# A graph layer on one core: the h part of the gates made in the edge phase, node tiles over four windows, x loads on SyncE's queue

## The chip, the cores and the metric

One core of one Trainium2 chip runs the whole program. The metric is device microseconds of that core for one launch. Engines: TensorE (PE; its weight loads are PEld), VectorE (DVE), ScalarE (ACT), GpSimd (POOL) and SyncE (SP, which here only issues DMAs).

## The reference, cut to what matters

There are 6,250 nodes with 256 features and 200,000 edges, sorted by destination. A graph layer is followed by a feed-forward part for the upper half of the nodes:

```python
x0 = layernorm(x)                      # per node
h = (x0 - mean) * rsqrt(var + EPS) * gamma + beta      # per feature, over all nodes
feat_in, feat_out = h @ W_in + b_in, h @ W_out + b_out
a_in  = segment_sum(feat_in[src] * iw, dst)
a_out = segment_sum(feat_out[dst] * ow, src)
xi = concat(a_in, a_out) @ W_x2i + b_x2i               # 512 -> 512
hh = h @ W_h2h                                         # 256 -> 512
gate = sigmoid(xi[:, :256] + hh[:, :256]); new = tanh(xi[:, 256:] + hh[:, 256:])
x = x + new + gate * (h - new)
x = x + ffn(layernorm(x))              # router weight, top half of the nodes, 256 -> 1024 -> 256
```

## The kernel before, in words

All matrix products on the features are float32. The work goes through four stages.

**Prologue.** ACT issues the DMAs of the edge lists (lines 644 to 652), the parameters (655 to 660) and x (664 to 666). SP meanwhile clears a table of 257 MB in DRAM, 40 slots of 6.4 MB (`clear`, line 433): the first 8 without a wait, the others as octets of windows are finished. DVE waits for all 15 edge DMAs (line 830) and then makes keys (`prepare(0)`).

**Edge windows.** 392 windows of 512 edges (`for w in range(NW)` on PE, ACT and DVE). For each window PE spreads one row of keys to all partitions (line 1298), ACT copies it from PSUM to `key_b` (682), DVE compares it four times, 128 x 512 each (983), and PE sums repeated keys with 16 small matmuls (1310). PE's order in window w is: spread w, sums of w-1 (which wait for DVE's comparisons of w-1), then a piece of node work. So whatever PE does as node work stands ahead of the spread of w+1. POOL scatters the results by indirect DMAs (581), at its own pace and far behind. The node work is hidden in the windows by number: statistics, centring and the squares of the normalised x (w 24 to 90), and from `NODE_AT` = 92 on the 49 node tiles of 128 nodes, one every two windows: in the first PE transposes h (1318, 1319), in the second `features` makes 256 + 256 columns with two calls (1326, 1327). ACT copies the transposed tile (689) and the out half (696) and stores both, `hT_table` and `fo_table` (705, 708); DVE adds the bias to the in half (1048). After the tiles, 52 windows from `SIGN_AT` = 196 on each have a Sign on ACT (742) that counts rows, and from `BASE_AT` on four small steps make the base nodes of the rows.

**Dense phase.** PE multiplies the table with the features, 13 groups of 25 chunks. SP loads the chunks.

**Node phase.** 25 batches of two node tiles. PE forms z in a PSUM bank for each tile with seven calls of 128 x 512: the bias (1464), two for h W_h2h from the reloaded transposed h (1466), two each for a_in and a_out (1468, 1470). ACT takes tanh out of PSUM (802, 803). DVE blends, normalises and makes the router's sum (1148 to 1170); POOL adds new + x (599), takes the power -1/2 (614) and adds the base rows (607). Two batches of PSUM banks are used in turn; PE's batch b waits for ACT's gates of b-2. Then come the search for the threshold, the lists and the feed-forward part.

Of the kernel before, what the change touches and what calls it, by code (L numbers as in the profile page):

```python
# [5 lines left out]
P = 128  # L6
# [3 lines left out]
def gnn_ffn(nc, x, src, dst, iw, ow, gamma, beta, w_in, b_in, w_out, b_out, w_x2i, b_x2i, w_h2h,  # L10
# [21 lines left out]
    WC = 4  # L32
# [35 lines left out]
    hT_table = nc.dram_tensor("hT_table", [NPAD, D], f32, kind="Internal").ap()  # L68
    xn_table = nc.dram_tensor("xn_table", [NPAD, D], f32, kind="Internal").ap()

    with ExitStack() as ctx:
# [48 lines left out]
        key_b = [first.take(WE) for _ in range(2)]  # L120
# [7 lines left out]
        SB = 4  # L128
        sq = [first.take(D) for _ in range(SB)]
        HB = 4  # L130
        hT = [first.take(D).rearrange("p (k n) -> p k n", k=2) for _ in range(HB)]
        fo_stage = [first.take(D) for _ in range(HB)]
        stats = first.take(NB * 6).rearrange("p (t s) -> p t s", t=NB)
# [13 lines left out]
        diag = first.take(WC * P).rearrange("p (c n) -> p c n", c=WC)  # L147
        row_no = first.take(SLOTS)
# [31 lines left out]
        pick_key = keep.take(HW // 2).bitcast(f16)  # L180

# [40 lines left out]
        wh = weights.take(2 * 2 * D).rearrange("p (k n) -> p k n", k=2)  # L222
        weights2 = Cut(idx_t, NT)
        bx_b = weights2.take(2 * D).bitcast(f32)
# [25 lines left out]
        hT_t = [pair(post) for _ in range(2)]  # L250
# [114 lines left out]
        hT_in = [sem(f"hT_in{i}") for i in range(2)]  # L365
# [45 lines left out]
        NODE_AT = 92  # L411
        SIGN_AT = NODE_AT + 2 * NB + 6
        BASE_AT = SIGN_AT + SLOTS + 4
        CLEAR_AIN_AT = BASE_AT + 40
# [10 lines left out]
        def _(sp):  # L425
# [55 lines left out]
            sp.dma_start(wh, w_h2h.rearrange("(k p) n -> p k n", p=P)).then_inc(post_w, 16)  # L481
            sp.dma_start(bx_b, b_x2i.partition_broadcast(P)).then_inc(post_w, 16)
# [5 lines left out]
            for b in range(BATCHES):  # L488
                t, n, s = BT * b, in_batch[b], b % 2
                if b >= 2:  # L490
                    sp.wait_ge(gate_psum, b - 1)
                sp.dma_start(hT_t[s][:, 0:n, :], hT_table[t * P:(t + n) * P, :].rearrange(
                    "(i p) d -> p i d", p=P)).then_inc(hT_in[s], 16)
# [147 lines left out]
        def _(act):  # L641
# [12 lines left out]
            with nc.allow_non_contiguous_dma(reason="parameters"):  # L654
                act.dma_start(w_io[:, :, 0:D], w_in.rearrange("(k p) n -> p k n", p=P)).then_inc(params_in, 16)
                act.dma_start(w_io[:, :, D:2 * D], w_out.rearrange("(k p) n -> p k n", p=P)).then_inc(params_in, 16)
# [4 lines left out]

            act.wait_ge(x_pad, 1)
            whole = x[0:(NB - 1) * P, :].rearrange("(t p) d -> p t d", p=P)
            act.dma_start(node_h[:, 0:XH, :], whole[:, 0:XH, :]).then_inc(x_in[0], 16)
            act.dma_start(node_h[:, XH:NB - 1, :], whole[:, XH:NB - 1, :]).then_inc(x_in[1], 16)  # L665
            act.dma_start(node_h[0:LAST, NB - 1, :], x[(NB - 1) * P:NODES, :]).then_inc(x_in[1], 16)
            act.dma_start(fo_table[NPAD:NPAD + P, :], zero[:, 0:D]).then_inc(fo_pad_saved, 16)
# [10 lines left out]
            def keep_keys(w):  # L678
                act.wait_ge(key_row, w + 1)
                if w >= 2:  # L680
                    act.wait_ge(m_done, w - 1)
                nc.scalar.activation(key_b[w % 2], banks[6 + w % 2][:, :], ACT.Copy).then_inc(key_sb, 1)  # L682

            def transposed(t):
                act.wait_ge(hT_psum, t + 1)
                if t >= HB:
                    act.wait_ge(feat_psum, t - HB + 1)
                    act.wait_ge(node_saved[t % HB], 32 * (t // HB))
# [3 lines left out]
            def f_out_rows(t):  # L692
# [3 lines left out]
                nc.scalar.activation(fo_stage[t % HB], banks[2 + t % 2][:, D:2 * D], ACT.Copy).then_inc(fo_ready, 1)  # L696

            def store_node(t):
# [5 lines left out]
                act.wait_ge(hT_ready, t + 1)  # L704
                act.dma_start(hT_table[t * P:(t + 1) * P, :],
# [4 lines left out]
            for w in range(NW):  # L710
# [20 lines left out]
                if at % 2 == 0 and 0 <= at // 2 < NB:  # L731
                    transposed(at // 2)
# [821 lines left out]
```

## Time and profile before

| what | us |
|---|---|
| median of 3 runs (4344.32 to 4356.34) | 4355.14 |
| the profiled execution | 4351.96 |
| its span in the trace | 4350.2 |

The span falls into the prologue (to 97 us, the first key copy), the windows (to about 1100), the dense phase (to 3759), the node phase (3759 to 4076) and the rest. Over the whole span PE is busy 87%, DVE 31%, ACT 18% and POOL 42%, but each stage has its own limit, so it is read stage by stage. The granted clock (PEclk) is given as a share of 2.4 GHz; 0.50 is the level of 1.2 GHz.

### The profile page before, as it was taken

How to read it: one execution, taken by the hardware profiler on the slowest of the kernel's cores; microseconds unless marked ns; L12 is line 12 of the kernel's file. 1: busy time of each engine (PE TensorE's matmuls, PEld its weight loads, DVE VectorE, ACT ScalarE, POOL GpSimd, SP SyncE). 2: the span in 40 equal slices, each digit the busy share in tenths (PEclk: the TensorE clock that was granted, in tenths of full speed). 3: DMA queues.
4: the chain of work that ended last, by engine and by line, in shares of the span. 5: the costliest groups of instructions: out<-in, count | busy, mean ns of one | idle time of the engine just before them, and what ended most of it. 6: DMA issues, size and time to landing. Idle time of an engine off the chain costs nothing.

```text
span 4350.2 us, 55759 instructions
## 1 busy us (share of the span) xinstructions
PE 3763.7 (87%) x21986; PEld 2903.8 (67%) x21986; DVE 1340.2 (31%) x3116; ACT 767.7 (18%) x1515; POOL 1844.9 (42%) x1794
## 2 busy tenths in 40 slices
PE   1357766555899999999999999999999999899598
PEld 0234333222788888888888888888888888644356
DVE  3797667999101011010101010101011010155611
ACT  0133223523111111111111111111111111111011
POOL 1587777787777777777770000000000000033132
PEclk7567776555899999999999999999999999999789
DMA  9609889995439495944445334434343433333111
GB/s 346 227 2 320 301 294 313 340 330 182 137 122 361 153 358 170 325 127 136 127 137 123 129 127 130 131 121 140 127 132 124 132 128 128 116 109 109 45 40 20
DMA packets 515326, 752.87 MB, mean 173 GB/s; under 512 B 63563, under 2 KB 351809, under 8 KB 515065
## 3 DMA queue, kind: packets, MB, share of 16 engines
q1 hardware_dynamic: 367276, 621.16, 43.2%
q10 hardware_dynamic: 92620, 119.95, 8.0%
q0 software_dynamic: 55168, 8.19, 1.9%
q8 instruction: 174, 2.85, 0.3%
q14 instruction: 88, 0.71, 0.0%
HBM read 378.16 MB, written 371.01 MB: 172 GB/s over the span
## 4 chain that ended last, share of the span: by engine, by line
PE 74%; DVE 12%; issue 7%; POOL 2%; ACT 2%; ACTq 1%; DMA 1%; SPq 0%; DVEq 0%; POOLq 0%
PE bank L1429 27%; PE bank L1441 25%; DVE work L983 8%; PE bank L1421 7%; PE bank L1513 2%; PE bank L1310 2%; PE bank L1531 2%; ACT work L682 2%; PE bank L1327 2%; PE bank L1326 2%; PE bank L1298 1%; POOL fin L599 1%; POOL fin L607 1%; DMA work<-edge_table 1%; ACTq L665 1%
## 5 line engine op out<-in xcount | busy, mean ns | idle before, releaser
L581 POOL DMA_INDIRECT edge_table<-payload,index x1568 | 1665.0, 1062 | 578.8 <-issue 475.1
L1429 PE MATMUL bank<-work 128*128 128x256 f32 (+1 forms) x5200 | 1224.2, 386 | 0.0
L1441 PE MATMUL bank<-fin,work 128*128 128x256 f32 x5096 | 1152.1, 379 | 0.0
L1429 PEld LDWEIGHTS bank<-work 128*128 128x128 f32 x5200 | 948.1, 190 | 178.2
L1441 PEld LDWEIGHTS bank<-fin,work 128*128 128x128 f32 x5096 | 965.0, 190 | 146.5 <-issue 6.2
L1119 DVE TENSOR_TENSOR aout<-aout,bank 128x512 f32<-128x512 f32 x300 | 203.0, 677 | 2147.0 <-PE bank L1429 2147.0
L773 ACT ACTIVATE work<-bank 128x512 f32<-128x512 f32 x637 | 346.8, 596 | 2167.4 <-PE bank L1421 2160.4
L983 DVE TENSOR_SCALAR work<-work,aout 128x512 bf16<-128x512 f32 x1568 | 647.3, 483 | 60.5 <-ACT work L682 59.8
L585 POOL MEMSET fin<- 128x2 f32 x1 | 0.1, 101 | 1469.6 <-DVE work L1129 1469.6
L1310 PEld LDWEIGHTS bank<-aout,work 128*128 128x128 bf16 x6272 | 200.7, 103 | 556.4 <-DVE work L983 513.8
L1310 PE MATMUL bank<-aout,work 128*128 128x6 bf16 (+1 forms) x6272 | 227.2, 168 | 350.1 <-DVE work L983 349.8
L1421 PEld LDWEIGHTS bank<-work 128*128 128x128 f32 x2548 | 352.8, 205 | 18.4 <-DMA work<-edge_table 5.6
L1421 PE MATMUL bank<-work 128*128 128x128 f32 x2548 | 353.9, 282 | 4.4 <-DMA work<-edge_table 4.4
L682 ACT ACTIVATE work<-bank 128x512 f32<-128x512 f32 x392 | 234.8, 599 | 619.2 <-PE bank L1298 617.2
L1298 PE MATMUL bank<-aout 128*128 128x512 f16 x392 | 210.0, 536 | 67.2 <-DVE aout L975 67.2
L599 POOL TENSOR_TENSOR fin<-fin 128x512 f32<-128x512 f32 (+1 forms) x25 | 42.8, 1711 | 162.7 <-ACT fin L803 162.7
L1298 PEld LDWEIGHTS bank<-aout 128*128 128x128 f16 x392 | 42.9, 110 | 93.8 <-DVE aout L975 68.7
L1466 PE MATMUL bank<-payload,fin 128*128 128x512 f32 x196 | 93.8, 601 | 0.0
L636 POOL DMA_INDIRECT out_dram<-work,fin x25 | 38.8, 1553 | 128.4 <-DVE work L1263 74.3
L1468 PE MATMUL bank<-payload,ain 128*128 128x512 f32 x196 | 92.1, 592 | 0.0
L1470 PE MATMUL bank<-payload,aout 128*128 128x512 f32 x196 | 92.1, 592 | 0.0
L1513 PE MATMUL bank<-ain,work 128*128 128x512 f32 (+1 forms) x224 | 90.6, 561 | 0.8 <-DVE ain L1247 0.8
(233 smaller groups left out, 1841.8 us busy)
## 6 DMA issues: line engine op xcount, KB each, us to landing
work<-edge_table SPq DMA_DIRECT2D x312, 1024.0 KB
edge_table<-work SPq DMA_DIRECT2D x40, 6272.0 KB
edge_table<-work ACTq DMA_DIRECT2D x3, 25088.0 KB, 109.8
edge_table<-payload,index POOLq DMA_INDIRECT x1568
work<-feat_out_table SPq DMA_DIRECT2D x52, 128.0 KB
work<-edge_table SPq DMA_DIRECT2D x13, 512.0 KB
feat_out_table<-work ACTq DMA_DIRECT2D x50, 128.0 KB, 17.0
h_table<-ain ACTq DMA_DIRECT2D x7, 896.0 KB, 12.6
```

The costliest lines, as they stand in the source:

```text
L581: pool.indirect_dma_start(table, bass.IndirectOffsetOnAxis(index[:, t:t + 1], 0), payload[:, t, :], None).then_inc(landed[w % 2][u], 16)
L682: nc.scalar.activation(key_b[w % 2], banks[6 + w % 2][:, :], ACT.Copy).then_inc(key_sb, 1)
L773: nc.scalar.activation(t_iw[g % 2], banks[g % 2][:, :], ACT.Copy).then_inc(tt_ready, 1)
L983: ins = nc.vector.tensor_scalar(same_M[w % 2][:, u, :], key_b[w % 2], key_c[:, t:t + 1], None, ALU.is_equal)
L1119: nc.vector.tensor_tensor(a, a, b, ALU.add).then_inc(aout_added, 1)
L1298: mm(banks[6 + w % 2][:, :], pick_key[:, w % HW:w % HW + 1].to_broadcast([P, P]), key16[:, w // HW, :], start=True, stop=True).then_inc(ke ...
L1310: ins = mm(banks[4 + o % 2][:, at:at + n], same_M[w % 2][:, u, P * x2:P * (x2 + 1)], pieces_1[:, w * U + u, 0:n], start=u == 0, stop=u == ...
L1421: ins = tr(banks[(g + b) % 2][:, i * P:(i + 1) * P], t[:, i, b * P:(b + 1) * P, 0], ident)
L1429: ins = mm(banks[2 + k % 2][:, f * D:f * D + nb * P], f_rows[:, i, f * P:(f + 1) * P], t[:, i, 0:nb * P, 1], start=i == 0, stop=i == SG - 1)
L1441: ins = mm(banks[4 + i // 2][:, i % 2 * D:(i % 2 + 1) * D], t_iw[(g + b) % 2][:, i * P:(i + 1) * P], f_in[:, ch * CB + b, :], start=False, ...
L1466: mm(z, hT_t[s][:, i, k * P:(k + 1) * P], wh[:, k, :], start=False, stop=False)
L1513: ins = mm(banks[4 + k % 2][:, 0:n * P], w1_s[:, kk, c * P:(c + 1) * P], picked_T[:, 4 * g:4 * g + n, kk * P:(kk + 1) * P], start=kk == 0, ...
```

## The change

It has three parts that go together.

1. The four DMAs that ACT issued after the parameters (x, and one pad) are issued by SP. SP now waits for the edge lists first, clears slot 0, loads x, and clears the other slots.
2. The node tiles stand four windows apart instead of two: transposes in the first, `features` in the third, and a new `h_part` in the fourth, which makes h W_h2h + b_x2i with three calls of 128 x 512 (the bias through one row of ones). ACT copies the result to `z_stage` and stores it in `z_table` (two DMAs a tile as before, the new one of 256 KB where the old had 128 KB). The `hT_table` is gone. The row counts (Sign) and base steps move ahead of the tiles, to windows 26 to 85. `features` and `h_part` have one PSUM bank each where `features` had two; the key rows have three buffers in SBUF where they had two.
3. In the node phase PE makes four calls a tile instead of seven. SP loads two tiles of z (512 KB) in place of two of transposed h (256 KB). DVE adds z to the PSUM bank and writes `gates` (two instructions a batch, 128 x 512), one batch ahead of the blend, and ACT takes tanh in place, with two instructions a batch instead of four. PE's batch b waits for DVE's adds of b-2.

```diff
-        NODE_AT = 92
-        SIGN_AT = NODE_AT + 2 * NB + 6
+        NODE_AT, NODE_EVERY = 92, 4
+        SIGN_AT = 26
...
-            for s in range(RING):
+            sp.wait_ge(edges_in, 16 * 15)
+            clear(0)
+            sp.wait_ge(x_pad, 1)
+            whole = x[0:(NB - 1) * P, :].rearrange("(t p) d -> p t d", p=P)
+            sp.dma_start(node_h[:, 0:XH, :], whole[:, 0:XH, :]).then_inc(x_in[0], 16)
+            sp.dma_start(node_h[:, XH:NB - 1, :], whole[:, XH:NB - 1, :]).then_inc(x_in[1], 16)
+            sp.dma_start(node_h[0:LAST, NB - 1, :], x[(NB - 1) * P:NODES, :]).then_inc(x_in[1], 16)
+            sp.dma_start(fo_table[NPAD:NPAD + P, :], zero[:, 0:D]).then_inc(fo_pad_saved, 16)
+            for s in range(1, RING):
...
             def keep_keys(w):
                 act.wait_ge(key_row, w + 1)
-                if w >= 2:
-                    act.wait_ge(m_done, w - 1)
-                nc.scalar.activation(key_b[w % 2], banks[6 + w % 2][:, :], ACT.Copy).then_inc(key_sb, 1)
+                if w >= KB:
+                    act.wait_ge(m_done, w - KB + 1)
+                nc.scalar.activation(key_b[w % KB], banks[6 + w % 2][:, :], ACT.Copy).then_inc(key_sb, 1)
...
+            def h_part(t):
+                act.wait_ge(z_psum, t + 1)
+                if t >= 2:
+                    act.wait_ge(node_saved[(t - 2) % HB], 32 * ((t - 2) // HB + 1))
+                nc.scalar.activation(z_stage[t % 2], banks[3][:, :], ACT.Copy).then_inc(z_ready, 1)
+
+            def store_h_part(t):
+                act.wait_ge(z_ready, t + 1)
+                act.dma_start(z_table[t * P:(t + 1) * P, :], z_stage[t % 2]).then_inc(node_saved[t % HB], 16)
...
+                t, step = (w - NODE_AT) // NODE_EVERY, (w - NODE_AT) % NODE_EVERY
+                if step == 0 and 0 <= t < NB:
+                    transposed(t)
+                if step == 0 and 0 <= t - 1 < NB:
+                    f_out_rows(t - 1)
+                if step == 1 and 0 <= t - 1 < NB:
+                    store_node(t - 1)
+                    h_part(t - 1)
+                if step == 2 and 0 <= t - 1 < NB:
+                    store_h_part(t - 1)
...
-                for i in range(n):
-                    z = banks[2 * s + i]
-                    nc.scalar.activation(gates[s][:, i, 0:D], z[:, 0:D], ACT.Tanh, scale=0.5)
-                    ins = nc.scalar.activation(gates[s][:, i, D:2 * D], z[:, D:2 * D], ACT.Tanh)
-                ins.then_inc(gate_out, 1)
+                act.wait_ge(gate_in, b + 1)
+                nc.scalar.activation(gates[s][:, 0:n, 0:D], gates[s][:, 0:n, 0:D], ACT.Tanh, scale=0.5)
+                nc.scalar.activation(gates[s][:, 0:n, D:2 * D], gates[s][:, 0:n, D:2 * D], ACT.Tanh).then_inc(gate_out, 1)
...
+            def add_h_part(b):
+                s = b % 2
+                v.wait_ge(gate_psum, b + 1)
+                v.wait_ge(z_in[s], 16 * (b // 2 + 1))
+                if b >= 2:
+                    v.wait_ge(newx_ready, b - 1)
+                    v.wait_ge(wsum_done, b - 1)
+                for i in range(in_batch[b]):
+                    ins = nc.vector.tensor_tensor(gates[s][:, i, :], banks[2 * s + i][:, :], z_t[s][:, i, :], ALU.add)
+                ins.then_inc(gate_in, 1)
+
+            add_h_part(0)
             for b in range(BATCHES):
                 n, t, s = in_batch[b], BT * b, b % 2
+                if b + 1 < BATCHES:
+                    add_h_part(b + 1)
                 v.wait_ge(gate_out, b + 1)
...
+            def h_part(t):
+                if t:
+                    pe.wait_ge(z_ready, t)
+                mm(banks[3][:, :], ones[0:1, :], bx_r, start=True, stop=False)
+                mm(banks[3][:, :], hT[t % HB][:, 0, :], wh[:, 0, :], start=False, stop=False)
+                mm(banks[3][:, :], hT[t % HB][:, 1, :], wh[:, 1, :], start=False, stop=True).then_inc(z_psum, 1)
...
-                at = w - NODE_AT
-                if 0 <= at // 2 < NB:
-                    if at % 2 == 0:
-                        h_transposes(at // 2)
-                    else:
-                        features(at // 2)
+                t, step = (w - NODE_AT) // NODE_EVERY, (w - NODE_AT) % NODE_EVERY
+                if 0 <= t < NB and step == 0:
+                    h_transposes(t)
+                if 0 <= t < NB and step == 2:
+                    features(t)
+                if 0 <= t < NB and step == 3:
+                    h_part(t)
...
-                    mm(z, ident[:, 0:1].to_broadcast([P, P]), bx_b, start=True, stop=False)
                     for k in range(2):
-                        mm(z, hT_t[s][:, i, k * P:(k + 1) * P], wh[:, k, :], start=False, stop=False)
-                    for k in range(2):
-                        mm(z, a_in[:, k, t * P:(t + 1) * P], wx[:, k, :], start=False, stop=False)
+                        mm(z, a_in[:, k, t * P:(t + 1) * P], wx[:, k, :], start=k == 0, stop=False)
```

On PE, a node tile of the windows. Before, the two calls of `features` (1326, 1327) are followed by a spread (1298) and the sums of one window (1310), and then by the next tile's transposes:

```order
L1326 MATMUL bank<-work 128x512
L1327 MATMUL bank<-work 128x512
L1298 MATMUL bank<-aout 128x512
L1310 MATMUL bank<-aout,work 128x6 x4
L1310 MATMUL bank<-aout,work 128x7
L1310 MATMUL bank<-aout,work 128x6 x3
L1310 MATMUL bank<-aout,work 128x7 x2
L1310 MATMUL bank<-aout,work 128x6 x2
L1310 MATMUL bank<-aout,work 128x7 x3
L1310 MATMUL bank<-aout,work 128x6
L1318 MATMUL bank<-work,ain 128x128
L1319 MATMUL bank<-work,ain 128x128
```

Now the spread is line 1322, the sums are 1334, the second call of `features` is 1351, and 1356 to 1358 are `h_part`:

```order
L1351 MATMUL bank<-work 128x512
L1322 MATMUL bank<-aout 128x512
L1334 MATMUL bank<-aout,work 128x6 x4
L1334 MATMUL bank<-aout,work 128x7
L1334 MATMUL bank<-aout,work 128x6 x3
L1334 MATMUL bank<-aout,work 128x7 x2
L1334 MATMUL bank<-aout,work 128x6 x2
L1334 MATMUL bank<-aout,work 128x7 x3
L1334 MATMUL bank<-aout,work 128x6
L1356 MATMUL bank<-work 128x512
L1357 MATMUL bank<-aout,work 128x512
L1358 MATMUL bank<-aout,work 128x512
```

Five calls of 128 x 512 stand within two windows where there were two; two windows without node work follow, the first of them but for the transposes.

On ACT, one node tile. Before (682 is the key copy, 689 the transposed tile, 696 the out half):

```order
L682 ACTIVATE work<-bank 128x512
L689 ACTIVATE work<-bank 128x256
L696 ACTIVATE work<-bank 128x256
L682 ACTIVATE work<-bank 128x512
L705 DMA hT_table<-work 128x256
L708 DMA feat_out_table<-work 128x256
```

Now (689 is the key copy, 695 the transposed tile, 702 the out half, 717 the new copy):

```order
L689 ACTIVATE work<-bank 128x512 x2
L695 ACTIVATE work<-bank 128x256
L702 ACTIVATE work<-bank 128x256
L689 ACTIVATE work<-bank 128x512
L711 DMA feat_out_table<-work 128x256
L717 ACTIVATE work<-bank 128x512
L689 ACTIVATE work<-bank 128x512
L721 DMA z_table<-work 128x512
```

One copy of 128 x 512 is new, between two key copies.

On DVE, one batch of the node phase. Before:

```order
L1148 TENSOR_TENSOR fin<-fin 128x512
L1150 SCALAR_TENSOR_TENSOR fin<-fin 128x512
L1152 SCALAR_TENSOR_TENSOR fin<-fin 128x512
L1155 BN_STATS fin<-fin 128x6 x2
L1158 BN_AGGR fin<-fin 128x2 x2
L1160 TENSOR_SCALAR fin<-fin 128x2
L1165 TENSOR_SCALAR fin<-fin 128x256 x2
L1170 SCALAR_TENSOR_TENSOR fin<-fin,index 128x256 x2
```

Now (1159 is the add of the h part of the next batch):

```order
L1159 TENSOR_TENSOR fin<-bank,fin 128x512 x2
L1172 TENSOR_TENSOR fin<-fin 128x512
L1174 SCALAR_TENSOR_TENSOR fin<-fin 128x512
L1176 SCALAR_TENSOR_TENSOR fin<-fin 128x512
L1179 BN_STATS fin<-fin 128x6 x2
L1182 BN_AGGR fin<-fin 128x2 x2
L1184 TENSOR_SCALAR fin<-fin 128x2
L1189 TENSOR_SCALAR fin<-fin 128x256 x2
L1194 SCALAR_TENSOR_TENSOR fin<-fin,index 128x256 x2
```

Two adds stand ahead of the blend of the batch before them.

## Rows read from the trace of the kernel before

**Rows 1.** Busy time in two stretches: PE, PEld, DVE, ACT, POOL, clock, DMA share, GB/s.

```profile
900.00:1000.00 100.00, 51.04 (x847) 26.35 (x848) 94.15 (x218) 29.32 (x49) 82.02 (x60) 0.50 0.96 324
3900.00:4000.00 100.00, 100.00 (x235) 44.27 (x234) 54.76 (x118) 9.71 (x32) 33.28 (x25) 1.00 0.35 105
```

**Rows 2.** Timeline of the prologue: start, us, engine, line, instruction, [idle before <-releaser].

```profile
3.15 0.45 ACTq L644 DMA_DIRECT2D fin<-dst_dram  x1
19.52 0.84 ACTq L652 DMA_DIRECT2D fin<-dst_dram  x1
26.34 0.17 DVE L832 TENSOR_TENSOR fin<-fin 128x4 f32<-128x4 int32 x1 [26.34 <-DMA fin<-dst_dram]
35.30 26.38 ACTq L665 DMA_DIRECT2D ain<-x_dram  x1
87.66 0.43 DVE L967 CAST fin<-aout 128x512 int32<-128x512 f32 x1 [31.56 <-ACT payload L674]
```

**Rows 3.** The key copy (line 682) by stretches: ACT busy, copies, clock, DMA share, GB/s.

```profile
386.00:897.40 511.40, 117.60 (x196) 0.66 0.94 313
925.00:1090.00 165.00, 55.68 (x94) 0.50 0.68 228
```

**Rows 4.** Timeline of ACT in the windows that square x.

```profile
328.12 0.60 ACT L682 ACTIVATE work<-bank 128x512 f32<-128x512 f32 x1 [0.17 <-PE bank L1298]
330.29 0.60 ACT L682 ACTIVATE work<-bank 128x512 f32<-128x512 f32 x1 [0.17 <-PE bank L1298]
```

**Rows 5.** Timeline of one node tile, PE and DVE.

```profile
553.65 0.38 PE L1298 MATMUL bank<-aout 128*128 128x512 f16 x1
553.83 3.25 DVE L983 TENSOR_SCALAR work<-work,aout 128x512 bf16<-128x512 f32 x8 [0.42 <-ACT work L682]
555.56 0.56 PE L1310 MATMUL bank<-aout,work 128*128 128x6 bf16 x16 [1.53 <-DVE work L983]
555.98 1.87 PE L1326 MATMUL bank<-work 128*128 128x512 f32 x2
559.35 0.51 PE L1298 MATMUL bank<-aout 128*128 128x512 f16 x1
560.52 3.26 DVE L983 TENSOR_SCALAR work<-work,aout 128x512 bf16<-128x512 f32 x8 [0.51 <-ACT work L682]
```

**Rows 6.** The same tile by single microseconds, columns as in rows 1.

```profile
555.00:556.00 1.00, 0.44 (x17) 0.44 (x17) 1.00 (x4) 0.01 (x1) 0.69 (x2) 1.00 1.03 349
558.00:559.00 1.00, 1.00 (x2) 0.15 (x1) 0.00 (x0) 0.00 (x0) 0.69 (x2) 0.50 1.02 334
```

**Rows 7.** Timeline of the node phase; the row of line 1119 is the page's.

```profile
3771.62 3.54 PE L1466 MATMUL bank<-payload,fin 128*128 128x512 f32 x4
3787.39 1.76 DVE L1148 TENSOR_TENSOR fin<-fin 128x512 f32<-128x512 f32 x1 [28.75 <-ACT fin L803]
3789.19 0.69 DVE L1150 SCALAR_TENSOR_TENSOR fin<-fin 128x512 f32<-128x512 f32 x1
3845.97 0.69 DVE L1148 TENSOR_TENSOR fin<-fin 128x512 f32<-128x512 f32 x1 [4.33 <-ACT fin L803]
3846.01 1.77 POOL L599 TENSOR_TENSOR fin<-fin 128x512 f32<-128x512 f32 x1 [5.97 <-ACT fin L803]
3846.70 1.64 DVE L1150 SCALAR_TENSOR_TENSOR fin<-fin 128x512 f32<-128x512 f32 x1
3847.10 1.88 PE L1468 MATMUL bank<-payload,ain 128*128 128x512 f32 x4
3853.56 0.08 DVE L1170 DVE_READ_ACCUMULATOR fin<-fin,index 128x1 f32 x1
3857.99 0.69 DVE L1148 TENSOR_TENSOR fin<-fin 128x512 f32<-128x512 f32 x1 [4.34 <-ACT fin L803]
4071.31 0.41 DVE L1148 TENSOR_TENSOR fin<-fin 128x256 f32<-128x256 f32 x1
L1119 DVE TENSOR_TENSOR aout<-aout,bank 128x512 f32<-128x512 f32 x300 | 203.0, 677 | 2147.0 <-PE bank L1429 2147.0
```

More of the change, by code:

```diff
@@ L119, in gnn_ffn @@
         same_M = [first.take(U * WE // 2).bitcast(bf16).rearrange("p (u n) -> p u n", u=U) for _ in range(2)]
-        key_b = [first.take(WE) for _ in range(2)]
+        KB = 3
+        key_b = [first.take(WE) for _ in range(KB)]
         w_io = first.take(2 * 2 * D).rearrange("p (k n) -> p k n", k=2)
@@ L128, in gnn_ffn @@
         SB = 4
+        sq_at = first.at
         sq = [first.take(D) for _ in range(SB)]
@@ L132, in gnn_ffn @@
         fo_stage = [first.take(D) for _ in range(HB)]
+        z_stage = [work[:, sq_at + 2 * D * i:sq_at + 2 * D * (i + 1)] for i in range(2)]
         stats = first.take(NB * 6).rearrange("p (t s) -> p t s", t=NB)
@@ L180, in gnn_ffn @@
         pick_key = keep.take(HW // 2).bitcast(f16)
+        wh = keep.take(2 * 2 * D).rearrange("p (k n) -> p k n", k=2)
         sort_a = Cut(ain_t, 2 * AW)
@@ L249, in gnn_ffn @@
         h_t = [pair(post) for _ in range(2)]
-        hT_t = [pair(post) for _ in range(2)]
+        z_t = [post.take(BT * 2 * D).rearrange("p (i n) -> p i n", i=BT) for _ in range(2)]
         gates = [post.take(BT * 2 * D).rearrange("p (i n) -> p i n", i=BT) for _ in range(2)]
@@ L364, in gnn_ffn @@
         h_in = [sem(f"h_in{i}") for i in range(2)]
-        hT_in = [sem(f"hT_in{i}") for i in range(2)]
+        z_in = [sem(f"z_in{i}") for i in range(2)]
+        gate_in = sem("gate_in")
+        bx_in = sem("bx_in")
+        z_psum = sem("z_psum")
+        z_ready = sem("z_ready")
         x_again = [sem(f"x_again{i}") for i in range(2)]
@@ L695, in f_out_rows @@
                     act.wait_ge(node_saved[t % HB], 32 * (t // HB))
-                nc.scalar.activation(fo_stage[t % HB], banks[2 + t % 2][:, D:2 * D], ACT.Copy).then_inc(fo_ready, 1)
+                nc.scalar.activation(fo_stage[t % HB], banks[2][:, D:2 * D], ACT.Copy).then_inc(fo_ready, 1)
             def store_node(t):
@@ L741, in _ @@
                             act.wait_ge(row_signs, k - 1)
-                        nc.scalar.activation(junk[k % 2][:, 0:NW - 1], banks[0][:, 1:NW], ACT.Sign, bias=row_half[:, k:k + 1],
+                        nc.scalar.activation(junk[k % 2][:, 0:NW - 1], banks[2][:, 1:NW], ACT.Sign, bias=row_half[:, k:k + 1],
                                              scale=-1.0, accum_out=row_w[:, k:k + 1]).then_inc(row_signs, 1)
@@ L982, in compare @@
                     t = w * U + u
-                    ins = nc.vector.tensor_scalar(same_M[w % 2][:, u, :], key_b[w % 2], key_c[:, t:t + 1], None, ALU.is_equal)
+                    ins = nc.vector.tensor_scalar(same_M[w % 2][:, u, :], key_b[w % KB], key_c[:, t:t + 1], None, ALU.is_equal)
                 ins.then_inc(m_done, 1)
@@ L1043, in node_steps @@
                     scale_shift(0)
-                at = w - NODE_AT
-                if at % 2 == 0 and 0 <= at // 2 - 1 < NB:
-                    t = at // 2 - 1
+                t = (w - NODE_AT) // NODE_EVERY - 1
+                if (w - NODE_AT) % NODE_EVERY == 0 and 0 <= t < NB:
                     v.wait_ge(feat_psum, t + 1)
-                    nc.vector.tensor_tensor(f_in[:, t, :], banks[2 + t % 2][:, 0:D], b_in_b, ALU.add).then_inc(feat_ready, 1)
+                    nc.vector.tensor_tensor(f_in[:, t, :], banks[2][:, 0:D], b_in_b, ALU.add).then_inc(feat_ready, 1)
                     if t % XC == 1 and t // XC + 1 < NX:
@@ L1454, in _ @@
             pe.wait_ge(sums_done, 2)
-            pe.wait_ge(post_w, 16 * 7)
+            pe.wait_ge(post_w, 16 * 5)
             for b in range(BATCHES):
```

72 lines of the change are left out of this document (26 added, 46 removed).

## The prediction, made before the changed kernel ran

> **What bounds the kernel now.** The busy times by stretch come first, because each stage has another limit. Late in the windows PE is half busy at a clock of 0.50 and DVE is busy 94%; in the node phase PE is busy 100% at 1.00 and DVE 55% [rows 1]. Then the timelines of the places the change touches. In the prologue they show ACT's DMA queue standing on x while DVE waits 31.56 us for ACT's first copies [rows 2]. In the windows the count of key copies gives the pace: 94 windows in 165.0 us are 1.76 us a window without node work, and the 196 windows from the first node tile on took 511.4 us, which is 10.44 us for four [rows 3]. The dense phase in the middle keeps PE full and is untouched; it starts when the windows end, so a microsecond won or lost in the windows is one at the end. POOL's scatters lag far behind the windows and start with them, so they move along.
>
> So there are three places on the path: the prologue (shorter), the windows (more PE work, spread otherwise), and the node phase (less PE work, more for DVE).
>
> **Prologue.** DVE's wait of 31.56 us in front of line 967 ends with ACT's copies, which stand behind the x loads on ACT; the issue of one of these alone held the queue 26.38 us [rows 2]. On SP they hold nobody that counts: SP's next work are clears, and x is wanted only in window 24. With them gone ACT is free when PE's transposes are done; what is late next is ACT's own three copies, about 3 us. I take 29 us of the 31.56. Second, SP now clears nothing before the edges are in. The first edge DMA was issued in 0.45 us, yet 15 of them took until 20.4, over 1 us each, and the last landed in time for DVE's first instruction at 26.34 only [rows 2]. Without 6.4 MB clears beside them I expect DVE to start at about 18. Bounds: 0 (the issues are slow by themselves) and 12; I take 8. The clears start later; they follow the pace of the windows anyway. Sum: -37 us.
>
> **Windows 26 to 91.** The Sign instructions now stand among the statistics. In the windows that square x, ACT is the engine that has no room: from one key copy to the next 2.17 us, with a wait of only 0.17 ahead of the copy [rows 4]. A Sign of 391 columns should cost as much as a copy, 0.5 us. In some 15 windows it lengthens the loop by 0.4, elsewhere it falls into ACT's idle time. +6 us (0 to 12). Where the Signs stood before they were hidden (1.76 us a window there, as without), so nothing comes back.
>
> **Node tiles.** The path goes round PE, ACT and DVE: DVE's comparisons end, PE makes the sums, its node work, the next spread, ACT copies it, DVE compares. In the row of rows 5, from the release at 555.56 to the next comparison at 560.52 there are 4.96 us, of which 3.37 are `features` (555.98 to 559.35), done at the low clock (0.50 at 558, after 1.00 at 555 when PE had stood 1.53 us) [rows 5, 6]. At the high clock four instructions of 128 x 512, two calls, take 1.72 us, at the low one twice that; the rows are 1.88 and 3.54 with the overlap [rows 7]. I write the new tile at the high clock, from T, the end of the comparisons before `features`:
> PE: sums 0.5, `features` 1.75, spread 0.4, so 2.65; ACT's copy 0.65, comparison at 3.3. PE goes on without a wait: sums 0.4, `h_part` 3 x 0.86, spread 0.4, done at 6.05. Copy 0.65, so the comparison of the next tile's first window runs from 6.7 to 8.35. PE: sums, transposes and spread, done at 7.4; ACT has the hT copy and the out half (256 columns each, 0.8 us by the copy of 512 at 0.60, rows 4) in front of the key copy, done at 8.45; comparison to 10.1. That is the next T, since the stretch to the following `features` waits for nothing else: 10.1 us for four windows. The extra copy of z on ACT and its store fall between; they can delay a comparison that is not on this path. Six scalings of h (4 us each on DVE, partly under its waits) add 0.3 a tile: 10.4 us, just the 10.44 of today.
> At the low clock throughout, `features`, `h_part`, spreads and sums double: T + 15.3 us.
> What the clock will do decides. PE now has one run of 7.3 us without a wait, then two waits of about 0.9 us in 2.7 us. Today one wait of 1.53 us is enough for a stretch of low clock of more than 3 us in nearly each tile [rows 5, 6], and it costs half of its length, 1.7 us. The third `key_b` does not help, as PE's order and not the buffer sets when a spread is made. I take two thirds of the tiles with such a stretch: 10.4 + 1.1 = 11.5 us, against 10.44, times 49 tiles: +52 us. Ends: +0 (never) and +85 (each tile: 12.15). Doubt beyond: the all-low case, +238.
> The Trainium skill (TensorE: Matmul & The Clock Gate, "A second HAM failure mode: psum-queue depth-cycling") says that PE standing briefly between groups makes the clock go to and fro, and that the throughput falls by the low stretches. The trace agrees with the two levels in one tile [rows 6]; by that rule alone the new tile would pay in every period, +85 us, which makes 4340 in all.
>
> **Node phase.** Today a batch takes 12.02 us, from one blend to the next (3845.97 to 3857.99): 14 calls of 0.86 on PE, which is always busy [rows 1, 7]. Eight calls remain: 6.9 us. DVE's own chain for a batch, blend to router sum, lasts from 3845.97 to 3853.64, 7.67 us, with 4.3 us of waiting behind it [rows 7]. To this come two adds of PSUM and SBUF, 128 x 512; the dense phase has the same instruction at 677 ns [rows 7]: 1.4 us. The gates are then ready ahead of time, so DVE waits no more for ACT. DVE's period is 7.67 + 1.4 = 9.1, and 9.2 with the gaps: DVE becomes the bound, and PE stands 2.3 us a batch.
> POOL could shift this. In the first batch, with POOL idle, the instruction of line 1150 took 0.69 us; with POOL's adds beside it 1.64 [rows 7]. So about 1.9 of the 7.67 us are POOL's doing. In the new order POOL's new + x comes right behind its power, beside DVE's last instructions, and the base rows beside the adds. Bounds: 7.3 us (all of POOL's work meets nothing) would leave PE with its low stretches as the bound, 8.6; all 3.5 us of it in DVE's way gives 10.8. I stay with 9.2, as the same two POOL instructions must meet a DVE that is never idle.
> The Trainium skill (SBUF — State Buffer, "Who interferes with whom") has DVE and GpSimd lock each other out for a whole instruction when DVE reads two SBUF operands, and not when it reads one. The 1.64 us agrees [rows 7]. The adds read one, so base rows under them would be free: by it the batch is about 8.8, 10 us less in all.
> The start: seven weight DMAs become five and the load of transposed h is no longer waited for, 1 to 2 us earlier; the first two batches have fewer calls but the low clock at first, as today (3.54 us for four instructions at 3771), and the adds. The first blend comes at about 3785.7 instead of 3787.4. The last stands 24 periods on, less one add: 3785.7 + 24 x 9.2 - 2 = 4004.5 in today's time, against 4071.3 [rows 7]. -66 us. Loads of z are 512 KB where 256 KB landed in a few us; they are issued nearly two batches ahead and should cost nothing, 2 us a batch if they did.
> What follows (search, lists, feed-forward part) is as before.
>
> **Sum.** Against the profiled execution's 4352 (3 us under the median of the runs, 4355): 4352 - 37 + 6 + 52 - 66 = 4307 us.
>
> **Rivals.**
> A. The clock stays high in the tiles. For it: the run without a wait is twice as long, and each wait is shorter than today's 1.53. Against it: the waits come in a pair. Windows cost nothing: 4255.
> B. Slower than before: the tiles at the low clock through both `features` and `h_part`. PE is then in front of the spread for 3.4 + 5.2 us in a tile. For it: in the row of rows 5 all of `features` ran low. Against it: PE is busy nearly all the time in such a tile, and it is at 1.00 wherever it is (node phase, rows 1). It decides from 12.7 us a tile, where +111 eats the gains; with a tile of 13.2 it is +135: 4390.
> C. The clock falls in the node phase. PE standing 2.3 us a batch goes to 0.50; eight calls at the low clock are 13.7 us, more than DVE's 9.2. PE runs nearly a batch ahead, and once it is late it does not stand, so a full low batch should be rare; if half of each is low the period is 10.3, if nearly all, 12. With 11.2: -20 instead of -66, 4353.
> D. The prologue does not give what it says: x on SP behind a clear comes late or the first copies wait for something else. Only the 8 us are won: 4336.
>
> **How the numbers follow.** A measurement of this kernel tells 0.3% (13 us) from no change: faster is under 4342, slower over 4368. Forecast 0.55, with its own range 4275 to 4340; A 0.15; B 0.15; C 0.10; D 0.05. Faster: 0.55 + 0.15 + part of D = 0.73; same: C and the rest of D, 0.12; slower: B, 0.15. The likeliest time is 4307. The range reaches into A and B, and takes in the bounds of tile and batch: 4260 to 4378.
>
> **What would show it.** Step by step in the profile after: first instruction of DVE at about 18 us and first key copy at about 60 (was 96.75); four windows between the node tiles at 11.5 us and a clock there of 0.7 to 0.9; dense phase starting about 20 us later than today; blends 9.2 us apart with PE about three quarters busy in the node phase and no wait of DVE for gates. The prediction is wrong in its sign if four windows of a tile take over 12.7 us, or if the blends stay over 11 us apart with PE at 0.50.

## The result, and the profile after

| | before | after |
|---|---|---|
| median, us (9 runs each, same chip) | 4355.84 | 4394.75 (4370.1 to 4415.6) |
| the profiled execution | 4351.96 | 4410.03 |
| its span | 4350.2 | 4408.3 |

The changed kernel is slower: 1.0084 of the time before, 95% interval 1.0062 to 1.0105, which is 37 us (39 between the medians). The prediction said 4307 us and faster; the result lies outside its range. After's profiled execution is 15 us above its median, so the ledger below, made from two profiled spans, explains +58 and not +39; 15 us are 0.3 us for each of the 49 node tiles, and a tile read from this trace is uncertain by about that much.

The ledger is cut at instructions that both kernels have: the key copies (ACT, line 682 before, 689 after) by their number, the MEMSET of DVE that ends the dense phase (3758.58 before, 3885.87 after) and the end of the last router sum (4075.0, 4132.8).

| from, to | before | after | difference | predicted |
|---|---|---|---|---|
| start, first key copy | 96.75 | 56.11 | -40.6 | -37 |
| copy of window 0, of 88 | 275.75 | 279.89 | +4.1 | +6 |
| window 88, 92 | 13.49 | 13.84 | +0.4 | 0 |
| window 92, 288 (49 node tiles) | 511.48 | 666.52 | +155.0 | +52 |
| window 288, 376 | 169.13 | 169.36 | +0.2 | 0 |
| window 376, end of the dense phase | 2691.99 | 2700.15 | +8.2 | 0 |
| node phase | 316.4 | 246.9 | -69.5 | -66 |
| the rest | 275.2 | 275.5 | +0.3 | 0 |

One row is wrong, by 103 us. First the two gains. The prologue in the timeline of the kernel after (columns as in [rows 2]):

```profile
3.14 0.45 ACTq L657 DMA_DIRECT2D fin<-dst_dram  x1
8.86 0.27 ACTq L665 DMA_DIRECT2D fin<-dst_dram  x1
15.95 0.17 DVE L843 TENSOR_TENSOR fin<-fin 128x4 f32<-128x4 int32 x1 [15.95 <-DMA fin<-dst_dram]
47.02 0.43 DVE L978 CAST fin<-aout 128x512 int32<-128x512 f32 x1 [1.49 <-ACT payload L681]
56.11 1.08 ACT L689 ACTIVATE work<-bank 128x512 f32<-128x512 f32 x2 [9.19 <-PE bank L1322]
```

The 15 edge DMAs are all issued by 9.1 us instead of 20.4, DVE starts at 15.95 instead of 26.34, and its wait for ACT's copies is 1.49 instead of 31.56 us [rows 2].

The node phase, one batch of DVE, from its adds to the next blend, with POOL's new + x (612) and base rows (620); the rows between them are left out:

```profile
3984.72 1.29 DVE L1159 TENSOR_TENSOR fin<-bank,fin 128x512 f32<-128x512 f32 x2
3985.93 0.68 DVE L1172 TENSOR_TENSOR fin<-fin 128x512 f32<-128x512 f32 x1
3990.09 1.27 POOL L612 TENSOR_TENSOR fin<-fin 128x512 f32<-128x512 f32 x1
3990.16 1.68 DVE L1189 TENSOR_SCALAR fin<-fin 128x256 f32<-128x256 f32 x2 [0.81 <-POOL fin L627]
3991.87 0.43 DVE L1194 SCALAR_TENSOR_TENSOR fin<-fin,index 128x256 f32<-128x256 f32 x1
3991.91 1.50 POOL L620 TENSOR_TENSOR fin<-fin 128x512 f32<-128x512 f32 x1 [0.55 <-DVE fin L1189]
3992.22 1.48 DVE L1194 SCALAR_TENSOR_TENSOR fin<-fin,index 128x256 f32<-128x256 f32 x1
3995.05 0.68 DVE L1172 TENSOR_TENSOR fin<-fin 128x512 f32<-128x512 f32 x1
```

From blend to blend (1172) it is 9.12 us, against 12.02 [rows 7]; 9.2 was predicted. DVE never waits for gates any more, it is the bound, and PE nearly keeps its clock: 0.95, busy 85%, in the first of these stretches (columns as in [rows 1]); the second is within the node tiles:

```profile
4000.00:4100.00 100.00, 85.04 (x181) 35.04 (x180) 87.31 (x177) 12.70 (x22) 37.61 (x34) 0.95 0.54 173
900.00:1000.00 100.00, 85.10 (x584) 38.00 (x582) 53.18 (x137) 25.32 (x50) 77.75 (x74) 0.65 0.82 278
```

In the node tiles neither PE nor DVE is full, and the clock is 0.65. The key copies of 196 windows, the row that answers to the first of [rows 3]:

```profile
349.80:1016.30 666.50, 117.61 (x196) 0.68 0.82 278
```

666.5 / 49 = 13.6 us for four windows, against 10.44 before and 11.5 predicted. One such tile in the timeline, PE and then DVE, which answers to [rows 5] (1322 spread, 1334 sums, 1350 and 1351 `features`, 1356 to 1358 `h_part`, of which 1356 is the bias through one row):

```profile
586.13 0.59 PE L1322 MATMUL bank<-aout 128*128 128x512 f16 x1
587.29 0.59 PE L1334 MATMUL bank<-aout,work 128*128 128x6 bf16 x16 [0.58 <-DVE work L994]
587.74 2.06 PE L1350 MATMUL bank<-work 128*128 128x512 f32 x2
589.59 1.91 PE L1351 MATMUL bank<-work 128*128 128x512 f32 x2
591.30 0.63 PE L1322 MATMUL bank<-aout 128*128 128x512 f16 x1
591.72 0.61 PE L1334 MATMUL bank<-aout,work 128*128 128x6 bf16 x16
592.27 2.07 PE L1356 MATMUL bank<-work 1*128 1x512 f32 x2
594.27 2.08 PE L1357 MATMUL bank<-aout,work 128*128 128x512 f32 x2
596.13 1.91 PE L1358 MATMUL bank<-aout,work 128*128 128x512 f32 x2
597.84 0.63 PE L1322 MATMUL bank<-aout 128*128 128x512 f16 x1
...
592.60 1.67 DVE L994 TENSOR_SCALAR work<-work,aout 128x512 bf16<-128x512 f32 x4 [3.20 <-ACT work L689]
599.14 4.94 DVE L994 TENSOR_SCALAR work<-work,aout 128x512 bf16<-128x512 f32 x12 [4.54 <-ACT work L689]
```

PE stands nowhere between 587.29 and 599, yet each call (two instructions) takes 1.9 to 2.08 us, the price at 1.2 GHz; a single microsecond in it:

```profile
593.00:594.00 1.00, 1.00 (x2) 0.00 (x0) 1.00 (x4) 0.00 (x0) 0.91 (x1) 0.50 1.07 374
```

DVE stands 3.20 us behind `features` and 4.54 us behind `h_part`. In the waits of 400 to 1000 us (us in total, times, longest) this is DVE's main one:

```profile
DVE work L994 <- ACT work L689: 259.5, 94, 4.5
```

Not every tile is like this one. By the timeline of all 49, `features` runs for the most part at 1.2 GHz in each, but `h_part` does so in 21 only. From one `features` to the next such a tile takes 15.2 us in the mean; the other 28, where the clock is back before the bias call or within it, take 12.5.

### The profile page after: what moved, and what is told of

It is laid out like the page before. It is cut to its first block, busy times and chain, and to the rows that moved or that the text cites. A ratio compares the mean times of both kernels' runs of the same rounds, so it can differ in the third digit from the quotient of the medians.

```text
span 4408.3 us, 55838 instructions
## 1 busy us (share of the span) xinstructions
PE 3865.6 (88%) x21986; PEld 2936.3 (67%) x21986; DVE 1370.8 (31%) x3165; ACT 791.5 (18%) x1516; POOL 1822.9 (41%) x1794
## 4 chain that ended last, share of the span: by engine, by line
PE 74%; DVE 10%; issue 7%; POOL 6%; DMA 2%; ACT 1%; POOLq 0%; ACTq 0%; SPq 0%; DVEq 0%
PE bank L1464 26%; PE bank L1476 25%; PE bank L1456 7%; DVE work L994 5%; POOL edge_table L594 4%; PE bank L1544 2%; PE bank L1350 2%; PE bank L1562 2%; PE bank L1351 2%; PE bank L1356 1%; PE bank L1357 1%; PE bank L1334 1%; PE bank L1358 1%; ACT work L689 1%; DVE fin L1189 1%
## 5 line engine op out<-in xcount | busy, mean ns | idle before, releaser
L1499 PE MATMUL bank<-payload,ain 128*128 128x512 f32 x196 | 102.2, 647 | 39.2 <-DVE fin L1159 28.4
L1499 PEld LDWEIGHTS bank<-payload,ain 128*128 128x128 f32 x196 | 37.0, 197 | 93.8 <-issue 49.7
L1350 PE MATMUL bank<-work 128*128 128x512 f32 x98 | 96.5, 1087 | 0.0
L1351 PE MATMUL bank<-work 128*128 128x512 f32 x98 | 92.8, 1050 | 0.0
```

The lines of the kernel that those rows point to most:

```text
L1350: mm(banks[2][:, :], hT[t % HB][:, 0, :], w_io[:, 0, :], start=True, stop=False)
L1351: mm(banks[2][:, :], hT[t % HB][:, 1, :], w_io[:, 1, :], start=False, stop=True).then_inc(feat_psum, 1)
```

## The experiments

The question is why a tile takes 13.6 us. Theory 1: the one-row bias call (1356) keeps PE's clock low, though PE is busy. Its rivals: the waits around the tile lower the clock (then the call doesn't matter), or the length of the chain itself counts, five calls in two windows ahead of the spreads, at whatever clock. "Tile" below is the time from the key copy of window 92 to that of 288, over 49. Kernels that were timed together share their runs of the kernel before, and each ratio is against these; their medians were 4351.58, 4360.16 and 4368.04 us in the three groups.

**The bias through 128 rows.** The changed kernel; the call has the same 512 columns and gives the same result, as 127 of the 128 rows meet zero weights.

```diff
-        bx_r = diag.rearrange("p c n -> p (c n)")[0:1, :]
+        bx_r = diag.rearrange("p c n -> p (c n)")
...
-                    act.dma_start(bx_r, b_x2i.rearrange("(o n) -> o n", o=1)).then_inc(bx_in, 16)
+                    act.dma_start(bx_r, b_x2i.partition_broadcast(P)).then_inc(bx_in, 16)
...
-                mm(banks[3][:, :], ones[0:1, :], bx_r, start=True, stop=False)
+                mm(banks[3][:, :], ident[:, 0:1].to_broadcast([P, P]), bx_r, start=True, stop=False)
```

> The bias call of h_part reads 128 rows (row 0 of ones, the rest zero weights) in place of one row; number, shape and time of the calls stay. Theory 1, the one-row call is what keeps TensorE at 0.50 through a whole tile: the stretches at 0.50 end during features as in the kernel before, four windows of a tile fall from 13.6 to 11.5 or 12 us, the time falls by 70 to 100 us, to about 4310. Theory 2, the longer run of calls and the pair of waits keep it low whatever the calls read: tile and time stay at 13.6 us and 4395.

Measured: 4336.8 us, ratio 0.9964 [0.9951, 0.9977]; the tile 12.27 us, the clock over its 196 windows 0.78 instead of 0.68:

```profile
348.70:949.90 601.20, 117.53 (x196) 0.78 0.91 308
```

And PE in one tile:

```profile
589.83 1.68 PE L1351 MATMUL bank<-work 128*128 128x512 f32 x2
591.35 0.38 PE L1322 MATMUL bank<-aout 128*128 128x512 f16 x1
591.97 1.10 PE L1356 MATMUL bank<-work 128*128 128x512 f32 x2
592.92 1.02 PE L1357 MATMUL bank<-aout,work 128*128 128x512 f32 x2
```

In this tile the clock comes back within `features` and stays. Over all tiles the instructions tell it (ns of one: least, median, most); the first row is the changed kernel, the other two are this one:

```profile
L1357 PE MATMUL bank<-aout,work x98: 592/697/1222, 361.3 to 1014.7; 128*128 128x512 f32 x98
L1357 PE MATMUL bank<-aout,work x98: 590/591/593, 359.5 to 948.3; 128*128 128x512 f32 x98
L1350 PE MATMUL bank<-work x98: 999/1061/1201, 353.7 to 943.9; 128*128 128x512 f32 x98
```

With 128 rows the call behind the bias (1357) is at the high clock in each of the 49 tiles; with one row it is at the low clock in 21. And the first call of `features` (1350) stands at the low clock in each of the 49.

One row against 128, with equal columns, is 52 us of the whole (1.0084 - 0.9964, of 4356), more than the whole loss against before. That is 1.1 us a tile; the two profiled tiles differ by 1.3. So theory 1 holds, for less than the 70 to 100 us expected: 12.27 is still over the 11.5 predicted.

**No bias.** The same place with the call left out: the h part lacks its bias.

```diff
-                mm(banks[3][:, :], ones[0:1, :], bx_r, start=True, stop=False)
-                mm(banks[3][:, :], hT[t % HB][:, 0, :], wh[:, 0, :], start=False, stop=False)
+                mm(banks[3][:, :], hT[t % HB][:, 0, :], wh[:, 0, :], start=True, stop=False)
```

> h_part has two calls, the bias b_x2i is left out of the computation. Theory 1: as with 128 rows, and one call less (0.86 us), so four windows of a tile at 10.6 to 11.2 us, time about 4265. Theory 2: only one call less at the low clock, 1.7 us a tile: 11.9 us, time about 4315.

Measured: 4288.69 us, ratio 0.9847 [0.9825, 0.9869], the tile 11.25 us. A call of 128 rows in this place costs 12.27 - 11.25 = 1.02 us, near its 0.86 at the high clock; the one-row call costs 13.60 - 11.25 = 2.35. The tile is just over the 10.6 to 11.2 expected, the time 24 us over the 4265.

**One-row calls where PE never waits.** The kernel before; in its node phase the bias call and the two calls for h W_h2h read one row, 6 of the 14 calls of a batch, so most of the h part is left out.

```diff
-                    mm(z, ident[:, 0:1].to_broadcast([P, P]), bx_b, start=True, stop=False)
+                    mm(z, ones[0:1, :], bx_b[0:1, :], start=True, stop=False)
...
-                        mm(z, hT_t[s][:, i, k * P:(k + 1) * P], wh[:, k, :], start=False, stop=False)
+                        mm(z, hT_t[s][0:1, i, k * P:(k + 1) * P], wh[0:1, k, :], start=False, stop=False)
```

> The kernel before, with the three calls 1464 and 1466 of each z reading one row instead of 128 (the h part of z is thus mostly left out); same number, shape and order of calls, PE never waits in this phase before. Theory 1, one-row calls do not count as work for the clock: it falls to 0.50 in stretches of the node phase though PE is busy 100%, and the period of a batch grows from 12.0 to 16 us or more, the time by 100 to 290 us. Theory 2: clock 1.00, period 12.0, time 4352.

Measured, one run: 4443.23 us, 83 us over its group's median, and a batch of 15.1 us (six blends from 3909.7 to 3985.3) where it was 12.02; both are somewhat less than expected. The node tiles, which the edit leaves alone, take 10.53 us here and 10.44 in the kernel before, so the 83 us do not come from there. The node phase in two stretches and one microsecond of it:

```profile
3900.00:4000.00 100.00, 100.00 (x187) 37.82 (x185) 43.52 (x96) 7.28 (x24) 25.93 (x20) 0.85 0.29 84
4000.00:4100.00 100.00, 100.00 (x191) 38.10 (x191) 46.58 (x98) 8.49 (x28) 29.01 (x21) 0.86 0.31 92
```

```profile
3912.00:3913.00 1.00, 1.00 (x2) 0.34 (x1) 0.97 (x2) 0.00 (x0) 1.00 (x1) 0.50 0.81 247
```

PE is busy 100% as before, but the clock is 0.85 where it was 1.00, and 187 instructions pass in 100 us where there were 235 [rows 1]. PE waits for nothing from 3800 to 4100, so no wait is there to blame: one-row calls alone lower the clock. This is the cleanest showing of theory 1, though of one execution.

**Two key buffers.** The changed kernel with `KB = 2`.

> The changed kernel with two key buffers in SBUF (KB = 2) instead of three. The prediction said that the third one does nothing, since PE's order sets when a spread is made: tile 13.6 us as after. Rival: it hides part of ACT's copy, then the tile is 14 us or more.

Measured, one run: 4392.24 us, the tile 13.29. The third buffer does nothing in the changed kernel, as the prediction said; the 0.3 us between two kernels of the same pace is also how far profiled tiles differ. In this trace 19 tiles run `h_part` at the low clock, where the changed kernel's has 21.

**The prologue alone.** The kernel before with the x loads on SP.

```diff
+            sp.wait_ge(edges_in, 16 * 15)
+            clear(0)
+            sp.wait_ge(x_pad, 1)
...
+            sp.dma_start(node_h[:, 0:XH, :], whole[:, 0:XH, :]).then_inc(x_in[0], 16)
...
-            act.dma_start(node_h[:, 0:XH, :], whole[:, 0:XH, :]).then_inc(x_in[0], 16)
```

> The kernel before with only the x loads and the pad on SyncE behind the edges. If the prologue is independent of the rest: first key copy at 56 us in place of 97, everything after it as before, time 40 us under before: 4315. Rival: the clears, which start later, are behind the windows at their end and give back 10 us or more.

Measured: 4310.42 us, ratio 0.9906 [0.9885, 0.9926], and the key copy of window 376 comes 44 us earlier. It is 41 us at the median, as expected; this part of the change is sound by itself.

**The spread one window ahead.** The changed kernel; PE spreads the keys of w + 1 before the sums and the node work of w, which the third key buffer allows.

```diff
-                spread_keys(w)
+                if w == 0:
+                    spread_keys(0)
+                if w + 1 < NW:
+                    spread_keys(w + 1)
```

> The changed kernel, with PE spreading the keys of the next window before the sums and the node work of this one; nothing else. Theory: the tile costs what it costs because node work stands ahead of the next spread, so DVE has no keys. Then four windows of a tile come down from 13.6 to PE's own work, 9 to 12 us by the clock, and the windows without node work from 1.76 to 1.70: time 4395 - 100 to - 200, about 4240. Rival: DVE waits for the sums' banks and buffers anyway, no change.

Measured: 4313.39 us, ratio 0.9904 [0.9882, 0.9926], where about 4240 was expected; the tile 12.39 us, windows without node work 1.66 us (1.76 before). DVE in a tile:

```profile
585.46 1.67 DVE L994 TENSOR_SCALAR work<-work,aout 128x512 bf16<-128x512 f32 x4 [0.42 <-ACT work L689]
590.24 5.01 DVE L994 TENSOR_SCALAR work<-work,aout 128x512 bf16<-128x512 f32 x12 [3.10 <-ACT work L689]
```

A lead of one window covers what fits beside DVE's comparisons of a window, 1.67 us (the row at 585.46). It can't cover five calls in two windows, 4.3 us at the high clock and 8.6 at the low: DVE still stands 3.10 us once a tile, and PE stands in the other two windows. So the calls have to be spread too.

**The even kernel.** This lead, the bias through 128 rows, and the calls of a tile dealt out over its four windows, at most two in each.

```diff
+                if 0 <= t - 1 < NB and step == 0:
+                    h_part_2(t - 1)
+                if 0 <= t < NB and step == 1:
+                    features(t)
                 if 0 <= t < NB and step == 2:
-                    features(t)
+                    features_2(t)
```

Here `features` is the call of line 1350 alone, `features_2` that of 1351, and `h_part` (step 3) keeps the bias and the first call, `h_part_2` has the last.

> As e4_spread_ahead, with the bias call over 128 rows, and PE's five calls of a tile spread out: one each in the windows 2 and 3, two in the window 4, one in the window 1 of the next tile. Theory: in e4 the calls still stood five in two windows, so one lead of a spread could not cover them (12.4 us a tile); with at most two calls a window (1.7 us) the lead covers them, and a tile costs PE's or DVE's own work, 8 to 9.5 us. Time 4313 - 49 x 3.4 = about 4150 (4130 to 4200). Rival: the clock is low more often because PE has more small waits, a tile at 11 us or more, time over 4250.

Measured: 4177.38 us, ratio 0.9581 [0.9565, 0.9597]: faster than both, as expected (4130 to 4200). The tile is 8.89 us, and in the tiles PE's clock is 0.96:

```profile
400.00:700.00 300.00, 265.79 (x2718) 134.89 (x2717) 260.17 (x637) 116.34 (x238) 239.85 (x198) 0.96 0.99 332
```

**The even kernel with the one-row bias; the even kernel without the lead.** The first undoes the edit of the bias, the second the edit of the spread.

> The even kernel (spreads one window ahead, five calls spread over the four windows of a tile; 8.89 us a tile, 4177 us) with the bias call of the h part reading one row again. Theory 1 (the one-row call itself keeps the clock of TensorE low, whatever stands around it): the tile becomes 1.0 to 1.4 us longer, as between the changed kernel and the full-row one (13.6 against 12.3), 4225 to 4245 us. Rival (the one-row call hurts only where TensorE also waits for VectorE after it; where the next window's spread is always ahead, nothing is lost): tile 8.9 to 9.1, 4175 to 4187 us.

> The changed kernel with the full-row bias and the five calls spread over the four windows of a tile, but each spread behind the node work of the window before, as in the changed kernel. If the evenness alone gives the 8.9 us of the even kernel, 4177 us, the lead of the spread is worth nothing. If both are needed: each window has the round trip of about 1.6 to 1.8 us without a call plus a call of 0.86 (high clock) in it in three or four of four windows, that is 4 x 1.66 + 4.3 + transposes and their copies = 11 to 11.5 us, 4280 to 4310 us. If the clock falls with the round trips: 12.3 or more, 4337 us and over.

Their key copies of the 196 windows, the one-row kernel first:

```profile
328.60:798.00 469.40, 117.18 (x196) 0.87 0.99 335
```

```profile
348.80:826.40 477.60, 117.08 (x196) 0.96 0.99 333
```

One row: the clock falls from 0.95 (the even kernel's 196 windows) to 0.87 and the tile grows by 0.7 us to 9.58, half of what was expected; the whole stays the same, 4182.07 us (4174.3 to 4185.73) beside 4177.38, so on the total time my expectation was wrong. The 34 us that the windows lose are hidden, by something that is late anyway in the even kernel. Its chain of waits at the start of the dense phase, with PE's wait there:

```profile
940.98 47.06 DMA edge_table<-work
...
994.92 3.75 PE L1438 MATMUL bank<-work 128*128 128x256 f32 x8 [39.06 <-DMA work<-feat_out_table]
```

The clearing of the table ends at 988 us; SP loads nothing before that, and PE stands 39 us, where in the one-row kernel it stands 4.6. The DMA share of 0.99 in its tiles doesn't tell this by itself: the kernel without the lead has the same share at a longer tile. The wait does. So a microsecond won in the windows is no longer one at the end, as the prediction's view of the whole had it: that holds only while the windows end after the clearing.

Without the lead: 4222.91 us, ratio 0.9671 [0.9653, 0.9688], the tile 9.75 us; expected were 11 to 11.5 and 4280 to 4310. So dealing the calls out is the larger part: 2.5 us of a tile (12.27 to 9.75, both with the bias through 128 rows), and the clock goes from 0.78 to 0.96 with it; the lead gives 0.9 on top. So how the calls stand between the waits is a second cause beside the one-row call. This edit changes the clock and the length of the chain at once, and how the 2.5 us divide between these two is not shown.

**The same for the kernel before.** The kernel before with the x loads on SP, three key buffers and the lead, its node phase and its two calls a tile as they were.

> The kernel before with the x loads on SyncE, three key buffers and the spread one window ahead; node tiles, node phase and hT_table as before. The two calls of features (1.7 or 3.4 us) stand alone in one window of two. If the lead covers them a tile with its two windows goes from 6.8 to 4.5 or 5 us, windows without node work from 1.76 to 1.66: 4310 - 49 x 2 - 250 x 0.1 = about 4190. Rival: as without the lead, 4310.

Measured: 4225.78 us, ratio 0.9692 [0.9676, 0.9708]; about 4190 was expected. Four windows take 8.9 us here too, as expected, but PE then waits 20.96 us for the first load of the dense phase. The even kernel is 48 us better, so making the h part in the windows does pay where the windows are covered. It is less than the 69.5 us of the node phase. The dense phase starts 23 us later in the even kernel (PE's first merge at 994.92 against 971.54): the clearing ends later, and z_table has 6.4 MB more to write than hT_table, 19 us at the 332 GB/s above. That this is the cause is worked out, not shown by a run.

## Why the prediction was wrong

**The step that failed is the node tile**: 11.5 us for four windows predicted, 13.6 measured, +155 instead of +52 us. The mechanism was named (the path goes round PE, ACT and DVE, and PE's clock decides). Two terms in it were wrong:

- **The bias call.** The prediction took it for one of three equal ones at 0.86 us. It reads one row, and in its own place it costs 2.35 us: in 21 of 49 tiles the clock does not come back before the last call of `h_part`. Against a call of 128 rows that is 1.3 us a tile in the profiled executions (13.60 against 12.27), 1.1 by the ratios, and 0.7 even where the calls are dealt out. It is the larger part of the 2.1 us missed.
- **The two thirds.** The prediction let two thirds of the tiles have a low stretch of 1.7 us in cost, though it read of today's kernel that "nearly each tile" has one. With the full bias the first call of `features` stands at 1.2 GHz in all 49, and the tile takes 12.27 us; the prediction's own sum for "each tile" is 12.15. By its own price that is 0.6 of the other 0.8 us. The last 0.1 to 0.2 is of the size by which profiled tiles differ; in some tiles the low stretch also reaches into the bias call.

The rule named from the Trainium skill (TensorE: Matmul & The Clock Gate, "A second HAM failure mode: psum-queue depth-cycling") was put at 12.15 us a tile. The trace agrees with its direction: it stood nearer than the forecast, and the full-bias kernel, at 12.27, lands on it.

**Rival B has the right time, in part by luck.** It had the tile at the low clock through `features` and `h_part`, 13.2 us, and 4390 us in all; the runs show 13.6 and 4394.75. The tile above is what B describes, but only 21 of 49 are such tiles, at 15.2 us, close to the 15.3 that the prediction adds up for a tile all at the low clock. The other 28 take 12.5 us, and the mean of both falls near B's figure. B got 0.15 because "PE is busy nearly all the time in such a tile, and it is at 1.00 wherever it is". Its evidence was the node phase, where all calls read 128 rows. The kernel before has no one-row call of 512 columns at all, so its trace could not show this; the doubt belonged in the range as an unknown instruction, and then B's 4390 would have been inside.

The other steps:

- **Prologue**: right, -40.6 against -37. DVE starts at 15.95, two us earlier than expected, and waits 1.49 for ACT's copies where 3 were expected.
- **Windows 26 to 91**: right, +4.1 against +6.
- **Dense phase**: "untouched", +8.2 measured. 5.6 of it is one wait of PE for a chunk of the table (9.0 us against 3.4) just behind POOL's last scatter, where the chain has a DMA of 30.30 us, against 24.66 before. Why it differs was not tried.
- **Node phase**: right in its size, -69.5 against -66; the batch 9.12 against 9.2. PE is busy 85% there and not three quarters. The Trainium skill's rule (SBUF — State Buffer, "Who interferes with whom"), would have made it 8.8 with POOL's base rows under the adds. They don't run there: they start with the router sums, two-operand instructions, of which the one beside them takes 1.48 us and the one before it 0.43. So the trace agrees with the locking half of the rule. The free half stays open for the adds, as they never stood beside POOL in these batches. The same section of the Trainium skill excepts modes that use both ports, and counts `tensor_scalar` among the instructions that can enter them; the prediction left this out. The trace fits the exception: the two of line 1189 read one operand, stand beside POOL's new + x (3990.09), and take 1.68 us, where with POOL idle in the kernel before they took 0.74 (the row below). The sum came out because POOL's share moved and kept its size: lines 1174 and 1176 take 0.69 us each where 1150 and 1152 took 1.64, which is 1.9 us less, and lines 1189 and 1194 take 2.0 more. The step that placed the base rows was wrong. DVE also waits 0.81 us a batch for POOL's power (the row of line 1189), as before.

```profile
3852.09 0.74 DVE L1165 TENSOR_SCALAR fin<-fin 128x256 f32<-128x256 f32 x2 [0.82 <-POOL fin L614]
```

- **Rival A** (the clock stays high) needed what the even kernel has. **C** did not happen, the clock is 0.95. **D** did not happen.

## What to carry to other kernels

Where PE's work stands ahead of something that another engine waits for, deal it out so that no window has more of it than the lead covers: here the same calls, dealt out over four windows with the spread one ahead, took 8.9 us instead of 12 to 13.6. A broadcast through one row of ones saves no time over one that reads 128 rows (1.12 us against 1.10 at the high clock, 512 columns each), and it can take the clock of all that stands around it down. And before a term is priced from the nearest row, look whether that row has the same shape: an instruction that the trace has never shown belongs into the range, not into the sum alone.

## What was not expected of the hardware

- TensorE's granted clock falls to 0.50 while PE is busy 100%, if many of its calls read one row: 0.85 in the mean with 6 of 14 such calls, 1.00 without.
- In the changed kernel the clock had come back by the end of the bias call in 28 of 49 tiles, and stayed at 0.50 into the last call of `h_part` in the other 21; with 128 rows in that call it was back in all 49 before the next one. A single tile doesn't tell it, the mean over the 49 does: 0.68 against 0.78.
- Edge DMAs were issued by ACT in 0.23 to 0.63 us each with no clears of SP beside them; with the clears 15 of them took until 20.4 us.
